# Attention: probabilities turned in pairs of slots behind the values' product, other work re-placed

### Which function is being tuned?

```python
# per batch element (32), x: 64 x 256, context: 1601 x 256
q = rms_norm((layernorm(x) @ Wq).reshape(B, S, 16, 128), q_norm_w)
k = rms_norm((ctx @ Wk).reshape(B, 1601, 4, 128), k_norm_w)
v = (ctx @ Wv).reshape(B, 1601, 4, 128)
# 4 query heads share each key/value head
probs = softmax(einsum('bqhd,bkhd->bhqk', q, k) / sqrt(128))
x = x + einsum('bhqk,bkhd->bqhd', probs, v).reshape(B, S, 2048) @ Wo
x = x + recurrent(layernorm(x))      # not touched by the change
x = x + mixture_of_experts(layernorm(x))   # not touched
```

### What was edited?

The probabilities of slots 1 and 2, 3 and 4, 5 and 6 are turned in pairs at the end of places 0, 2 and 4, right behind the values' product, and slot 0 of the next product at the end of place 6; before, one slot was turned at the head of each place. ScalarE and VectorE take the slots at the head of the place behind (slot 0 at place 0 of the next step). The fold stands right behind the first pair. Scores, key and value projections, sums of squares, the mean of squares, the denominators and one exponential move to other places; within a place the order changes too.

```diff
--- before.py
+++ after.py
@@ -399,20 +399,24 @@
     CHUNKS = key_pieces(PADDED)
     NSC = QT * NC
 
-    SCORES = {0: [(0, 0), (1, 0)], 1: [(0, 1), (1, 1)], 2: [(0, 2), (0, 3)], 3: [(1, 2), (1, 3)]}
-    COMPLETE = {2: 0, 3: 1}
+    SCORES = {0: [(0, 0)], 1: [(1, 0), (0, 1)], 2: [(1, 1)], 3: [(0, 2), (0, 3)], 4: [(1, 2), (1, 3)]}
+    COMPLETE = {3: 0, 4: 1}
     HALVES = bounds(KEYS, KEYS // 2 + 1)
 
-    EXPS = {3: (0, 0), 4: (1, 0), 6: (0, 1)}
+    EXPS = {3: (0, 0), 5: (1, 0), 6: (0, 1)}
     LATE_EXP = (1, 1)
     NE = len(EXPS) + 1
     ORDER = [c for s in sorted(SCORES) for c in SCORES[s]]
 
 
-    KEY_AT = {1: 0, 2: 1, 4: 2, 5: 3}
-    VALUE_AT = [{0: 0, 2: 1, 4: 2, 6: 3}, {0: 4, 2: 5, 4: 6}]
-
-    SUM_AT = {3: 0, 4: 1, 5: 2, 6: 3}
+    KEY_AT = {1: 0, 3: 1, 5: 2, 6: 3}
+    VALUE_AT = [{0: 0, 3: 1, 5: 2, 6: 3}, {0: 4, 3: 5, 5: 6}]
+
+    SUM_AT = {2: (0,), 4: (1,), 6: (2, 3)}
+
+
+    TURN_AT = {0: (1, 2), 2: (3, 4), 4: (5, 6), 6: (0,)}
+    TAKE_AT = {0: (0,), 1: (1, 2), 3: (3, 4), 5: (5, 6)}
 
     SPLIT_AT = {(1, 2): 0, (1, 6): 1, (2, 1): 2, (2, 2): 3}
 
@@ -552,10 +556,9 @@
 
             return not (isinstance(b, int) and b in (-1, B - 1))
 
-        def turned(b, h, j):
-
-            off, i = (-1, j + 1) if j + 1 < NS else (0, 0)
-            return off, i, ((h + off) % 2 * NS + i) % 2
+        def bank_of(h, i):
+
+            return (h % 2 * NS + i) % 2
 
         def s_bank(n):
 
@@ -774,13 +777,13 @@
                         high_weights(WO_AT[j])
                     if scores and (h, j) == (0, 3) and not (isinstance(b, int) and b == B - 1):
                         load_context(b + 1)
-                    if scores if j == NS - 1 else values:
-                        off, i, bank = turned(b, h, j)
+                    for i in TAKE_AT.get(j, ()) if values else ():
+                        bank = bank_of(h - 1, i)
                         n = len(SLOTS[i])
                         rows = keys_of(SLOTS[i][0])
-                        act.wait_ge(pT_ready, at(b, h, off, NS, i + 1))
-
-                        wait_from(act, pv_done, at(b, h, off, NS, i - 1))
+                        act.wait_ge(pT_ready, at(b, h, -1, NS, i + 1))
+
+                        wait_from(act, pv_done, at(b, h, -1, NS, i - 1))
                         act.activation(pT[:rows, bank, 0:n, 0], pT_ps[bank][:rows, 0:n], ACT.Copy
                                        ).then_inc(pT_hi_ready, 1)
                     if project and j in KEY_AT:
@@ -867,6 +870,15 @@
                 wait_from(dve, o_stored[par], moved(b, h, -3))
                 dve.tensor_tensor(oT[:, par], o_ps[:], rden_b, ALU.mult).then_inc(o_ready, 1)
 
+            def probs_lo(b, h, i):
+
+                bank = bank_of(h - 1, i)
+                n = len(SLOTS[i])
+                rows = keys_of(SLOTS[i][0])
+                dve.wait_ge(pT_hi_ready, at(b, h, -1, NS, i + 1))
+                dve.tensor_tensor(pT[:rows, bank, 0:n, 1], pT_ps[bank][:rows, 0:n], pT[:rows, bank, 0:n, 0],
+                                  ALU.subtract).then_inc(pT_lo_ready, 1)
+
             def scale_scores(b, h, q, c):
 
                 n = ORDER.index((q, c))
@@ -892,28 +904,29 @@
                         if not (isinstance(b, int) and b == 0):
                             dve.wait_ge(rq_ready, KH)
                         dve.tensor_copy(rqb[:], rq[:, bass.ds(b * PAIRS, PAIRS)]).then_inc(rqb_ready, 1)
-                    if scores if j == NS - 1 else values:
-                        off, i, bank = turned(b, h, j)
-                        n = len(SLOTS[i])
-                        rows = keys_of(SLOTS[i][0])
-                        dve.wait_ge(pT_hi_ready, at(b, h, off, NS, i + 1))
-                        dve.tensor_tensor(pT[:rows, bank, 0:n, 1], pT_ps[bank][:rows, 0:n], pT[:rows, bank, 0:n, 0],
-                                          ALU.subtract).then_inc(pT_lo_ready, 1)
+                    taken = TAKE_AT.get(j, ()) if values else ()
+                    pieces = SCORES.get(j, []) if scores else []
+                    for i in taken[:1]:
+                        probs_lo(b, h, i)
+                    for piece in pieces[:1]:
+                        scale_scores(b, h, *piece)
+                    if norm and j == 1:
+                        mean_squares(b, h)
+                    if project and j in KEY_AT and j == 3:
+                        keys_hi(b, h, KEY_AT[j])
+                    for i in taken[1:]:
+                        probs_lo(b, h, i)
+                    for piece in pieces[1:]:
+                        scale_scores(b, h, *piece)
+                    if project and j in KEY_AT and j != 3:
+                        keys_hi(b, h, KEY_AT[j])
                     if values and j == NS - 1:
                         output(b, h)
-                    if scores and j in SCORES:
-                        scale_scores(b, h, *SCORES[j][0])
-                    if project and j in KEY_AT:
-                        keys_hi(b, h, KEY_AT[j])
                     if project and j in VALUE_AT[h % 2]:
                         values_lo(b, h, VALUE_AT[h % 2][j])
-                    if scores and j in SCORES:
-                        scale_scores(b, h, *SCORES[j][1])
-                    if norm and j == 0:
-                        mean_squares(b, h)
-                    if values and j == 1:
+                    if values and j == 2:
                         denominators(b, h)
-                    if (values or norm) and j == 1:
+                    if (values or norm) and j == 2:
                         turn_factors(b, h, values, norm)
                     if scores and j in COMPLETE:
 
@@ -926,8 +939,8 @@
                         dve.tensor_scalar(shift[:, q:q + 1], row_max[:, q:q + 1],
                                           rqb[:, h * QT + q:h * QT + q + 1], -1.0, ALU.mult, ALU.mult
                                           ).then_inc(shift_ready, 1)
-                    if project and j in SUM_AT:
-                        sum_squares(b, h, 2, SUM_AT[j])
+                    for g in SUM_AT.get(j, ()) if project else ():
+                        sum_squares(b, h, 2, g)
 
             pipeline(dve, step)
 
@@ -990,8 +1003,9 @@
                                      start=i == 0, stop=i == 2)
                 last.then_inc(s_ready, 1)
 
-            def turn_probs(b, h, j):
-                off, slot, bank = turned(b, h, j)
+            def turn_probs(b, h, slot):
+                off = -1 if slot else 0
+                bank = bank_of(h + off, slot)
                 behind = TILES[SLOTS[slot][-1]][1] > HALVES[0][1]
                 pe.wait_ge(exp_ready, at(b, h, off, NE, NE if behind else NE // 2))
                 wait_from(pe, pT_lo_ready, at(b, h, off, NS, slot - 1))
@@ -1023,26 +1037,26 @@
 
             def step(b, h, scores, values, project, norm):
                 for j in range(NS):
-                    if scores if j == NS - 1 else values:
-                        turn_probs(b, h, j)
-                    if scores and j in SCORES:
-                        score_piece(b, h, *SCORES[j][0], norm)
+                    pieces = SCORES.get(j, []) if scores else []
+
+                    first = 1 if j == 3 else 2
+                    for piece in pieces[:first]:
+                        score_piece(b, h, *piece, norm)
                     if project and j in KEY_AT:
                         project_keys(b, h, KEY_AT[j])
-                    if j == 0:
-                        if project:
-                            project_values(b, h, VALUE_AT[h % 2][j])
-                        if values:
-                            add_values(b, h, j)
-                    else:
-                        if values:
-                            add_values(b, h, j)
-                        if project and j in VALUE_AT[h % 2]:
-                            project_values(b, h, VALUE_AT[h % 2][j])
+                    for piece in pieces[first:]:
+                        score_piece(b, h, *piece, norm)
+                    if project and j in VALUE_AT[h % 2] and j < NS - 1:
+                        project_values(b, h, VALUE_AT[h % 2][j])
+                    if values:
+                        add_values(b, h, j)
+                    if project and j in VALUE_AT[h % 2] and j == NS - 1:
+                        project_values(b, h, VALUE_AT[h % 2][j])
+                    for slot in TURN_AT.get(j, ()):
+                        if values if slot else scores:
+                            turn_probs(b, h, slot)
                     if norm and j == 0:
                         fold_sums(b, h)
-                    if scores and j in SCORES:
-                        score_piece(b, h, *SCORES[j][1], norm)
 
             pipeline(pe, step)
```

### What did one profiled run look like?

The page is one execution under the profiler, slowest core; times in us unless marked ns, Lnnn a source line. Parts: engine busy times, 40 slices in busy tenths (PEclk is TensorE's granted clock), DMA queues, the critical chain, the costliest instruction groups (busy, mean ns, idle before and its releaser), DMA issues. The chain is left out here.

```text
span 3474.6 us, 80854 instructions
## 1 busy us (share of the span) xinstructions
PE 3214.9 (93%) x22266; PEld 3079.0 (89%) x22266; DVE 2463.2 (71%) x6777; ACT 2073.0 (60%) x4099; POOL 1419.8 (41%) x1087
## 2 busy tenths in 40 slices
PE   8999999999999999999999999999999996875464
PEld 6899999999999999999999999999999995774353
DVE  6577777777777777777777777777777773676211
ACT  6666666666666666666666666666666662221232
POOL 4454444444444444444444444444444431110585
PEclk9999999999999999999999999999999998987787
DMA  5322222222222222222222222222222227330688
GB/s 196 132 78 77 77 81 78 81 77 77 77 78 77 77 77 77 77 77 77 82 78 80 78 77 77 77 78 77 77 77 77 77 80 167 69 80 15 172 208 201
DMA packets 246636, 316.69 MB, mean 91 GB/s; under 512 B 96432, under 2 KB 197424, under 8 KB 246576
## 3 DMA queue, kind: packets, MB, share of 16 engines
q1 hardware_dynamic: 225856, 246.21, 22.7%
q10 hardware_dynamic: 8432, 50.86, 4.2%
q0 software_dynamic: 12288, 18.88, 2.9%
HBM read 263.59 MB, written 52.28 MB: 91 GB/s over the span
## 5 line engine op out<-in xcount | busy, mean ns | idle before, releaser
L667 POOL TENSOR_TENSOR attn_kT_lo<-attn_kT_raw,attn_kT_hi 128x416 fp32r<-128x416 f32 (+1 forms) x512 | 497.6, 972 | 936.8 <-DVE attn_kT_hi L811 936.8
L900 DVE TENSOR_TENSOR attn_pT<-attn_pT 128x512 fp32r<-128x512 f32 (+1 forms) x896 | 575.8, 643 | 124.4 <-ACT attn_pT L784 111.7
L1020 PE MATMUL attn_o_ps<-attn_pT,attn_v_hi 128*128 128x256 f32 (+1 forms) x3328 | 642.5, 284 | 7.5 <-DVE attn_pT L900 1.8
L883 DVE CUSTOM_DVE_ANT_0 attn_probs<-attn_s,attn_row_b 128x416 f32<-128x416 f32 (+1 forms) x1024 | 570.3, 566 | 56.2 <-PE attn_s L989 55.5
L735 ACT ACTIVATE attn_probs<-attn_probs,attn_shift,attn_rqb 128x801 f32<-128x801 f32 (+1 forms) x512 | 537.9, 1051 | 76.9 <-DVE attn_shift L926 76.9
L1020 PEld LDWEIGHTS attn_o_ps<-attn_pT,attn_v_hi 128*128 128x128 f32 (+1 forms) x3328 | 549.6, 188 | 33.2 <-DVE attn_pT L900 24.3
L784 ACT ACTIVATE attn_pT<-attn_pT 128x512 fp32r<-128x512 f32 (+1 forms) x896 | 500.4, 558 | 123.2 <-PE attn_pT L1003 122.9
L847 DVE TENSOR_TENSOR attn_v_lo<-attn_v,attn_v_hi 128x512 fp32r<-128x512 f32 (+1 forms) x448 | 291.8, 651 | 374.7 <-ACT attn_v_hi L759 374.7
L1003 PE MATMUL attn_pT<-handed_ident,attn_probs 128*128 128x128 f32 (+1 forms) x3328 | 512.8, 273 | 2.6 <-ACT attn_probs L735 0.7
L759 ACT ACTIVATE attn_v_hi<-attn_v 128x512 fp32r<-128x512 f32 (+1 forms) x448 | 254.0, 567 | 392.6 <-PE attn_v L967 332.0
L1020 PE MATMUL attn_o_ps<-attn_pT,attn_v_lo 128*128 128x256 f32 (+1 forms) x1664 | 464.1, 279 | 0.0
(11 more groups left out here) (196 smaller groups left out, 6224.2 us busy)
## 6 DMA issues: line engine op xcount, KB each, us to landing
attn_row_b<-scratch_rows SPq DMA_DIRECT2D x128, 544.0 KB, 3.8
attn_row_b<-scratch_rows SPq DMA_DIRECT2D x128, 416.0 KB, 3.6
kept_c_raw<-ctxT ACTq DMA_DIRECT2D x31, 1602.0 KB, 7.9
scratch_qT<-query_qw SPq DMA_DIRECT2D x16, 1024.0 KB, 4.4
attn_q_raw<-scratch_qT SPq DMA_DIRECT2D x32, 512.0 KB, 3.3
scratch_oT<-attn_oT SPq DMA_DIRECT2D x128, 128.0 KB, 1.8
rec_oT<-scratch_oT SPq DMA_DIRECT2D x32, 512.0 KB, 6.3
scratch_rows<-attn_factors_T SPq DMA_DIRECT2D x520, 1.9 KB, 1.3
```

Of the source, the lines that this page charges most:

```text
L667: pool.tensor_tensor(kT_lo[:, h % 2, a:z], kT_raw[:, g % 2, 0:z - a], kT_hi[:, h % 2, a:z], ALU.subtract).then_inc(kT_lo_ready, 1)
L883: dve.tensor_tensor_reduce(out=probs[:, h % 2, q, a:z], in0=s_bank(n)[:, 0:z - a], in1=krb[:, a:z], scale=1.0, scalar=LOWEST, op0=ALU.mult ...
L900: dve.tensor_tensor(pT[:rows, bank, 0:n, 1], pT_ps[bank][:rows, 0:n], pT[:rows, bank, 0:n, 0], ALU.subtract).then_inc(pT_lo_ready, 1)
L1020: last = pe.matmul(o_ps[:], v[:n, hh // 2, t, head], pT[:n, bank, i, low], start=t == 0 and n3 == 0, stop=t == NT - 1 and n3 == 2)
```

### How fast was the old version?

| what | value |
|---|---|
| time, median of 3 runs | 3473.71 us (3472.55 to 3475.07) |
| the profiled execution's own time | 3476.36 us, its span 3474.6 us |
| busy over the span | PE 93%, PEld 89%, DVE 71%, ACT 60%, POOL 41% |
| between 1000 and 2000 us | PE 997.82, PEld 977.45, DVE 777.10, ACT 670.70, POOL 420.23 us busy |
| granted TensorE clock, 1000 to 2000 us | 1.00 of full speed |

### What did the forecast say?

TensorE was taken to bound the attention stage, busy 997.82 of 1000 us. An added wait of 119 us less 65 us saved gave 54 us, shaded slightly: 3522 us, range 3455 to 3570.

### Did it help?

The kernel now needs 4.6% more time.

The changed kernel takes 3632.57 us (median, 3627.5 to 3638.43) against 3473.82 for the kernel before (median of four): 1.046 times as long, 95% interval 1.0448 to 1.0472, so 159 us slower. Over 128 steps that is 1.24 us a step.

What follows compares the result with a forecast made beforehand.

Steps and rivals of the forecast that it cites:

- the sum: Attention stage, 128 steps: 119 us of added wait less 65 us saved gives 54 us slower, shaded slightly.
- Term 1: End of place 0: TensorE waits 0.93 us a step for slot 0's low part, 119 us over 128 steps.
- ScalarE's queue: Place 0: value copy, an exponential and the queries' split stand ahead, so ScalarE reaches slot 0 only at 1533.12.
- Term 2: Places after place 0: claimed to have slack, so no wait was counted there.
- Term 3: TensorE's turns and the small slot's product: 0.5 us a step saved, 65 us over 128 steps.
- four switches between plain fp32 and fp32r: Score matmuls behind transposes: eight switches a step become four, at about 0.08 us each, saving 0.32 us a step.
- the small last slot: Its product was estimated to wait 0.2 us for low parts; turned with slot 5, it no longer waits.

### Why was the prediction wrong?

The direction was right and the size was not: 3522 us with a range up to 3570 was forecast, 3632.57 was measured. The step that failed is the sum, in three of its terms.

**Main cause, forecast and found.** TensorE sets the time of the attention stage (in the kernel before it was busy 997.82 us between 1000 and 2000), and the change turns the first slot of probabilities, slot 0, at the end of a step, where the product that needs it stands one score piece and one block of value projections later. Its copy on ScalarE and its subtraction on VectorE stand behind other work, so TensorE waits for the low part: in the profile of the changed kernel the product's idle time before it went from 7.5 to 134.8 us, all of it ended by VectorE. With the turn left late, and only an exponential and two sums of squares taken out of its way (with the last exponential moved too, for the second wait below), the kernel took 3470.99 us, the time before the change. There 0.24 us a step of this wait was left, about what the rest of the change saves. With that slot alone turned earlier, the wait at this place was gone, 1.24 us a step, and the kernel took 3511.43 us, since an exponential now came too late for the early turn (35.0 us) and the second wait stayed.

**Term 1, the wait, forecast 0.93 us a step, measured 1.24.** It was read off one even-to-odd head, taken for all, and counted up to the end of VectorE's subtraction. After even heads it came out: there the low part ends 0.92 to 0.94 us after the moment at which the undisturbed value projections would hand over. After odd heads it ends 0.63 us after that moment, and 1.56 where a context split (the copy of a piece of the next context to its high part, 0.9 us) stands in ScalarE's queue too, so the mean of all heads is 1.01; the forecast named the split and left it out of the sum. Then the product started another 0.05 to 0.28 us behind VectorE's end, 0.15 on the mean, which the forecast put at nothing; what makes it long or short stays open. And the product itself held 0.09 us more. By the starts of TensorE's records the value projections hold 2.57 us in place of 1.42. (1.24 - 0.93) x 128 is 40 us.

**What held the slot, half forecast.** The prediction blamed ScalarE's queue. Moving the exponential from ahead of the copy gave 65.7 us (3632.57 to 3566.83) and then stopped: after even heads VectorE was held almost as long by two sums of squares (1.09 us) that the change had gathered at the end of the step. With both exponentials moved, moving those sums as well gave 60.1 us more (3531.11 to 3470.99). Of the 1.15 us at the value projections the one exponential took 0.52, the sums 0.45, and 0.18 stayed, most of it after the heads with a context split. Clearing VectorE's queue alone was not tried. The Trainium skill, page "PSUM — Partial Sum Buffer", section "Engine vs sequencer instructions", says that the queues of ScalarE and VectorE are strictly first in, first out. The traces agree: in the kernel with both exponentials moved the slot's copy was done at 1511.42, and the subtraction still began only at 1512.29, behind the sums.

**Term 2, a wait that was not in the sum: 0.29 us a step.** The forecast held that later places have slack, and that was false. The mean squares were moved behind the subtraction of slot 1, whose copy stands behind the last exponential, and at even heads the scores wait for them 0.58 us. With that exponential put ahead of the value copy the kernel took 3598.86 us: 33.7 us of the loss.

**Term 3, the savings, forecast 0.5 us a step, measured 0.29.** The pairs were to save four switches between plain fp32 and fp32r at 0.08 us, 0.32 in all. They saved next to nothing: in the kernel before, a lone turn and the score piece behind it held TensorE 0.36 + 0.66 us, so two of each 2.04; as a pair with two score pieces it is 0.79 + 0.66 + 0.57 = 2.02. The long first matmul went away, but the first turn of a pair holds 0.43 us instead of 0.36: by the starts of the single records a transpose steps 0.11 us to the next one, and only 0.03 to an fp32r matmul, so the 0.08 us by which the matmul is longer is given back by the transpose ahead of it. What was saved came from the small last slot, turned earlier: its product and the turn beside it fell from 1.05 and 1.16 us (odd and even heads) to 0.79 and 0.71, so about 0.36 us a step, more than the 0.2 of the forecast. The rest of the change, pairs and new places together, gave about 0.07 of that back.

The terms close: (1.24 + 0.29 - 0.29) x 128 = 159 us, as measured.

### What carries over to other kernels?

Before a producer is moved closer to its consumer, walk through the queue of every engine between them and write down what stands ahead, for each kind of iteration; the latest queue decides, and clearing one of two equal ones shows only half the gain. Price a switch between kinds of work by the whole run from one start to the next, with the neighbours, not by the one long step that shows it. When work is gathered at one place to tidy another, look at what comes right behind that place.

### What was not expected of the hardware?

Behind four plain fp32 transposes of 128x128 the first fp32r matmul of a score piece holds TensorE 0.27 us and the next 0.19, which looks like a price for the switch. But the four transposes hold 0.36 us ahead of an fp32r matmul, and 0.43 ahead of four more transposes (0.79 for the eight less 0.36). The 0.08 us that the matmul shows is thus nearly made up for by the transposes ahead of it, and grouping them saves about 0.02 us per pair. Why the last transpose hands over earlier stays open.
